# Six pieces of a copy in flight instead of three, row loads ahead of two stages, and one gather moved, in a graph-attention kernel

## What was changed

`copy_chunks` lets six pieces be in flight (`IN_FLIGHT`), on six semaphores. The gather of the first rows of the tiles and its store into `begin` leave the end of `weighted_scatter` and stand in `node_projections`, the gather ahead of its scatters and the store behind its last loads. The buffers and semaphores of the row loads of `node_hidden` and `node_output` are allocated ahead of the two joining passes, in two phases of their own, and `join_tiles` issues the loads of the first three supers (`AHEAD`) behind its own loads: three of xl for `node_hidden`; three of xl2 and three of x1 for `node_output`.

```diff
@@ -21,6 +21,8 @@
 M = 4
+IN_FLIGHT = 6
+AHEAD = 3
@@ -222,9 +224,10 @@
         to, frm = k["x1_chunks"][i]
-        if i >= 3:
-            eng.wait_ge(k["x1_copied"][i % 3], 16 * (i // 3))
-        eng.dma_start(to, frm).then_inc(k["x1_copied"][i % 3], 16)
+        c = i % IN_FLIGHT
+        if i >= IN_FLIGHT:
+            eng.wait_ge(k["x1_copied"][c], 16 * (i // IN_FLIGHT))
+        eng.dma_start(to, frm).then_inc(k["x1_copied"][c], 16)
@@ -663,14 +666,13 @@
         place_t = [ph.sb(f"place_t{q}", [P, NC, P], I32) for q in range(2)]
-        last_f, at_first = ph.sb("last_f", [P, R.tiles]), ph.sb("at_first", [P, NC], I32)
+        last_f = ph.sb("last_f", [P, R.tiles])
         dfirst, dlast = ph.sb("dfirst", [P, 512]), ph.sb("dlast", [k["h1"], 514])
...
         bank = [chain_ps, count_ps]
-        zeros, cleared, at_first_in = ph.sb("zeros", [P, pads[0].shape[1]]), ph.sem("cleared"), ph.sem("at_first_in")
+        zeros, cleared = ph.sb("zeros", [P, pads[0].shape[1]]), ph.sem("cleared")
         ends_in, values_out, values_in = ph.sem("ends_in"), ph.sems("values_out", 2), ph.sems("values_in", 2)
-        begin_in = ph.sem("begin_in")
         gathered, added = ph.sems("gathered", U), ph.sem("added")
@@ -699,15 +701,10 @@
                              values[whole * P:k["n"]].rearrange("(p o) -> p o", o=1)).then_inc(values_in[q], 16)
-            sp.wait_ge(at_first_in, 16 * NC)
-            for c in range(NC):
-                n = min(P, T - c * P)
-                sp.dma_start(k["begin"][0:1, c * P:c * P + n], at_first[0:n, c:c + 1]).then_inc(begin_in, 16)
             sp.wait_ge(ends_in, 32)
...
             sp.wait_ge(cleared, 16 * len(pads))
-            sp.wait_ge(begin_in, 16 * NC)
@@ -943,7 +940,7 @@
                     for i, copied in enumerate(k["x1_copied"]):
-                        pool.wait_ge(copied, 16 * ((k["x1_copies"] - i + 2) // 3))
+                        pool.wait_ge(copied, 16 * ((k["x1_copies"] - i - 1) // IN_FLIGHT + 1))
                 pool.wait_ge(s["sidx_ready"], t.n + 1)
@@ -954,13 +951,7 @@
             pipeline(pool, SETS, U, [(6, scatter), (1, gather)])
-            pool.wait_ge(values_out[1], 16 * NC)
-            for c in range(NC):
-                pool.indirect_dma_start(at_first[:, c:c + 1], None, rowv.rearrange("(v o) -> v o", o=1),
-                                        bass.IndirectOffsetOnAxis(k["first_dst_i"][:, c:c + 1], 0),
-                                        bounds_check=rowv.shape[0] - 1).then_inc(at_first_in, 16)
             pool.wait_ge(added, 16 * M * SETS)
-            pool.wait_ge(at_first_in, 16 * NC)
@@ -1036,7 +1027,7 @@
-def node_projections(nc, k, x1, w_parts, xl, xe):
+def node_projections(nc, k, x1, w_parts, xl, xe, rowv):
@@ -1075,6 +1066,7 @@
         s = {n: ph.sem(n) for n in names}
+        at_first, at_first_in, begin_in = ph.sb("at_first", [P, NC], I32), ph.sem("at_first_in"), ph.sem("begin_in")
         block = ctx.enter_context(nc.Block())
@@ -1095,8 +1087,13 @@
             pipeline(sp, R.tiles, UNROLL, [(0, R.first(load)), (19, R.final(store))], R.tiles - 1)
+            sp.wait_ge(at_first_in, 16 * NC)
+            for c in range(NC):
+                n = min(P, k["t"] - c * P)
+                sp.dma_start(k["begin"][0:1, c * P:c * P + n], at_first[0:n, c:c + 1]).then_inc(begin_in, 16)
             for q in range(U):
                 sp.wait_ge(stored[q], 16 * ((R.supers - q) // U + 1))
+            sp.wait_ge(begin_in, 16 * NC)
@@ -1211,6 +1208,10 @@
         def _(pool):
+            for c in range(NC):
+                pool.indirect_dma_start(at_first[:, c:c + 1], None, rowv.rearrange("(v o) -> v o", o=1),
+                                        bass.IndirectOffsetOnAxis(k["first_dst_i"][:, c:c + 1], 0),
+                                        bounds_check=rowv.shape[0] - 1).then_inc(at_first_in, 16)
             stage, scatter = row_scatters(nc, pool, at, scattered, lambda S, j: lr[S.q][:, j, F + H:2 * (F + H)],
@@ -1536,7 +1537,7 @@
-def join_tiles(nc, k, name, oute, H, weights=None):
+def join_tiles(nc, k, name, oute, H, weights=None, ahead=()):
@@ -1579,6 +1580,10 @@
             sp.wait_ge(ends_in, 16 * NC)
+            for q in range(AHEAD):
+                for table, buffers, arrived in ahead:
+                    ap, _ = k["rows"].dram(table, Tile(0, q * J, AHEAD * J, True), buffers[q].shape[2])
+                    sp.dma_start(buffers[q][:], ap).then_inc(arrived[q], 16)
@@ -1774,7 +1779,7 @@
-def node_hidden(nc, k, xl, oute, w_parts, xl2, xe2):
+def node_hidden(nc, k, xl, oute, w_parts, xl2, xe2, ls, l_in):
@@ -1786,7 +1791,6 @@
         b = combined_buffers(ph, U, H, oute.shape[1])
-        ls = [ph.sb(f"l{q}", [P, J, F]) for q in range(U)]
         mix = [ph.sb(f"mix{q}", [P, F]) for q in range(3)]
@@ -1798,7 +1802,7 @@
         hT, scaled = ph.ps("hT", [P, F]), ph.ps("scaled", [P, F])
-        l_in, stored, scattered = ph.sems("l_in", U), ph.sems("stored", U), ph.sems("scattered", U)
+        stored, scattered = ph.sems("stored", U), ph.sems("scattered", U)
         names = COMBINED + ("turned", "hT_ready", "hT1_ready", "hT2_ready", "op_ready",
@@ -1808,6 +1812,8 @@
                 S, w = Super(t), R.width(t)
+                if t.static and S.n < AHEAD:
+                    return
                 wait_count(sp, s["mixed"], S.start - (U - 1) * J)
@@ -1957,7 +1963,7 @@
-def node_output(nc, k, xl2, oute, x1, out):
+def node_output(nc, k, xl2, oute, x1, out, ls, l_in, xs, x_in):
@@ -1973,9 +1979,7 @@
         neg, own_ps = small[:, 0:R.tiles], own[:, 0:R.tiles].rearrange("p (t h) -> p t h", h=1)
-        ls = [ph.sb(f"l{q}", [P, J, F]) for q in range(U)]
-        xs = [ph.sb(f"x{q}", [P, J, F]) for q in range(U)]
-        l_in, x_in, stored = ph.sems("l_in", U), ph.sems("x_in", U), ph.sems("stored", U)
+        stored = ph.sems("stored", U)
         names = COMBINED + ("y_ready", "tables_ready")
@@ -2085,7 +2091,7 @@
              "lastidx": ph.sb("lastidx", [P, rows.tiles], I32), "neg": ph.sb("neg", [P, rows.tiles]),
-             "x1_copied": ph.sems("x1_copied", 3),
+             "x1_copied": ph.sems("x1_copied", IN_FLIGHT),
              "x1_copies": N // 400 + 1,
@@ -2132,15 +2138,20 @@
             early.close()
-            node_projections(nc, k, x1, w1, xl1, xr1)
+            node_projections(nc, k, x1, w1, xl1, xr1, rowv)
         edge_softmax(nc, k, "ed1", xl1, xr1, oute1, flags_d, ranks_d, k["a1"], H)
...
             w2 = halves(second, "w2_part", F1, F2 + 2)
-            join_tiles(nc, k, "join1", oute1, H, (W2l, W2r, w2, k["a2"], 1))
-            node_hidden(nc, k, xl1, oute1, w2, xl2, xr2)
+            given = Phase(nc, second, "given")
+            ls, l_in = [given.sb(f"l{q}", [P, J, F1]) for q in range(3)], given.sems("l_in", 3)
+            join_tiles(nc, k, "join1", oute1, H, (W2l, W2r, w2, k["a2"], 1), ((xl1, ls, l_in),))
+            node_hidden(nc, k, xl1, oute1, w2, xl2, xr2, ls, l_in)
         edge_softmax(nc, k, "ed2", xl2, xr2, oute2, flags_d, ranks_d, k["a2"], 1)
-        join_tiles(nc, k, "join2", oute2, 1)
-        node_output(nc, k, xl2, oute2, x1, out)
+        given = Phase(nc, ctx, "given2")
+        ls, l_in = [given.sb(f"l{q}", [P, J, D]) for q in range(5)], given.sems("l_in", 5)
+        xs, x_in = [given.sb(f"x{q}", [P, J, D]) for q in range(5)], given.sems("x_in", 5)
+        join_tiles(nc, k, "join2", oute2, 1, None, ((xl2, ls, l_in), (x1, xs, x_in)))
+        node_output(nc, k, xl2, oute2, x1, out, ls, l_in, xs, x_in)
```

## The computation

```python
loop = jnp.arange(x.shape[0])                  # N = 50000 nodes, D = 256
h = jnp.maximum(_layernorm(x, axis=-1), 0.0)
x = x + segment_sum(edge_weight[:, None] * h[dst], src, N)          # 50000 edges, sorted by dst
h = jnp.maximum(_layernorm(x, axis=-1), 0.0)
src, dst = concat([src, loop]), concat([dst, loop])

def gatv2_conv(x, Wl, Wr, att, bias, heads, ch, concat):
    xl = (x @ Wl).reshape(n, heads, ch)
    xr = (x @ Wr).reshape(n, heads, ch)
    g = xl[src] + xr[dst]
    e = jnp.einsum('ehc,hc->eh', leaky_relu(g, 0.2), att)
    p = jnp.exp(e - segment_max(e, dst)[dst])
    alpha = p / segment_sum(p, dst)[dst]
    out = segment_sum(alpha[:, :, None] * xl[src], dst, n)
    return (out.reshape(n, heads * ch) if concat else out.mean(axis=1)) + bias

h = relu(gatv2_conv(h, W1l, W1r, a1, b1, 4, 128, True))
x = x + gatv2_conv(h, W2l, W2r, a2, b2, 1, 256, False)
```

## Baseline

| what | value |
|---|---|
| time, median of 3 runs | 6363.96 us (6355.83 to 6369.61) |
| profiled execution, time | 6360.01 us |
| profiled execution, span | 6358.3 us |
| VectorE (DVE) busy | 5009.2 us (79%) |
| TensorE (PE) busy | 4633.6 us (73%) |
| GpSimd (POOL) busy | 3874.0 us (61%) |
| ScalarE (ACT) busy | 3841.6 us (60%) |
| DMA moved | 1365.06 MB, mean 215 GB/s |

### One profiled run, no edit

The page is one execution under the profiler, slowest core; times in us unless marked ns, Lnnn a source line. Parts: engine busy times, 40 slices in busy tenths (PEclk is TensorE's granted clock), DMA queues, the critical chain, the costliest instruction groups (busy, mean ns, idle before and its releaser), DMA issues. The chain is left out here.

```text
span 6358.3 us, 125894 instructions
## 1 busy us (share of the span) xinstructions
PE 4633.6 (73%) x25998; PEld 3875.2 (61%) x25998; DVE 5009.2 (79%) x20948; ACT 3841.6 (60%) x10322; POOL 3874.0 (61%) x3946
## 2 busy tenths in 40 slices
PE   1356565666999999978888859999999978881000
PEld 1244444445999999944444449999999955551000
DVE  3366666665888888889999959998999989994666
ACT  0122222224777777779999958888888854442333
POOL 1488888884333333344444448888888877775776
PEclk9677777778999999999999979999999999995555
DMA  7644444445666666589999955655555569997998
GB/s 235 178 81 81 81 81 81 81 81 121 215 222 217 212 220 221 207 304 352 352 348 348 336 185 198 203 184 195 178 190 174 178 206 290 292 288 254 326 314 278
DMA packets 689202, 1365.06 MB, mean 215 GB/s; under 512 B 104740, under 2 KB 315133, under 8 KB 688872
## 3 DMA queue, kind: packets, MB, share of 16 engines
q1 hardware_dynamic: 450456, 809.03, 39.0%
q0 software_dynamic: 226656, 500.50, 27.9%
q10 hardware_dynamic: 11824, 52.96, 2.2%
HBM read 862.14 MB, written 623.75 MB: 234 GB/s over the span
## 5 line engine op out<-in xcount | busy, mean ns | idle before, releaser
L1356 POOL DMA_INDIRECT ed_gl<-xl,ed_idx x784 | 834.0, 1064 | 625.7 <-ACT ed_v L1383 414.6
L1953 PE MATMUL np_op<-w_part,np_hTa 128*128 128x258 f32 x6256 | 1041.2, 288 | 43.9 <-DVE np_lr L1858 43.7
L1532 PE MATMUL ed_spread<-ed_xe,ed_pick 128*128 128x258 f32 x2352 | 738.1, 424 | 264.8 <-DVE ed_pick L1411 188.2
L1953 PEld LDWEIGHTS np_op<-w_part,np_hTa 128*128 128x128 f32 x6256 | 861.7, 190 | 69.7 <-issue 69.2
L1027 POOL DMA_INDIRECT xr<-np_lr,np_at x391 | 383.4, 980 | 804.1 <-ACT np_lr L1201 782.3
L1532 PEld LDWEIGHTS ed_spread<-ed_xe,ed_pick 128*128 128x128 f32 x2352 | 400.9, 196 | 680.4 <-DVE ed_pick L1411 466.8
L1239 PE MATMUL np_lp<-w_part,np_hTa 128*128 128x344 f32 x3128 | 771.9, 329 | 0.0
L952 POOL DMA_INDIRECT x<-l_sums,l_sidx x392 | 617.7, 1576 | 218.3 <-issue 187.7
L1367 ACT ACTIVATE ed_ab<-ed_g 128x512 f32<-128x512 f32 (+1 forms) x784 | 410.4, 524 | 376.6 <-DVE ed_g L1419 362.5
L1429 DVE CUSTOM_DVE_ANT_0 ed_ab<-ed_ab,kept_a,ed_g 128x128 f32<-128x128 f32 (+1 forms) x1960 | 635.9, 362 | 0.0
L719 ACT ACTIVATE l_sd<-l_mv,kept_eps 128x4 f32<-128x4 f32 x98 | 29.2, 298 | 1002.7 <-DVE l_mv L871 1002.7
(11 more groups left out here) (286 smaller groups left out, 13006.7 us busy)
## 6 DMA issues: line engine op xcount, KB each, us to landing
oute<-ed_out SPq DMA_DIRECT2D x49, 2080.0 KB
ed_xe<-xr SPq DMA_DIRECT2D x392, 258.0 KB
xl<-np_lr SPq DMA_DIRECT2D x65, 1548.0 KB
np_l<-xl SPq DMA_DIRECT2D x65, 1536.0 KB
ed_xe<-xr SPq DMA_DIRECT2D x392, 129.0 KB
oute<-ed_out SPq DMA_DIRECT2D x49, 1032.0 KB
xl<-np_lr SPq DMA_DIRECT2D x65, 774.0 KB
x<-in_x_dram SPq DMA_DIRECT2D x125, 400.0 KB, 4.5
```

The source lines that it names most:

```text
L1356: pool.indirect_dma_start(gl[t.slot % U][:].rearrange("p b w -> p (b w)"), None, xl, bass.IndirectOffsetOnAxis(idx[S.q][:, S.j:S.j + 1], 0 ...
L1532: ins = nc.tensor.matmul(spread[t.slot % 2][:, b, 0:WB], pick[t.slot % 3][:], xe_rows[c % 3][:, t.slot % 4, b, :], start=True, stop=True)
L1953: ins = nc.tensor.matmul(op[q][:, i, 0:G + 2], h[:, c * P:(c + 1) * P], w_parts[part][:, c, i, :], start=(n == 0), stop=(n == 3 * KC - 1))
```

## On the chip

New time over old: 0.9957, so close to no change.

The kernel after takes 6333.93 us (median of 5 runs, 6331.47 to 6335.09), the kernel before on the same chip 6359.25 us (median of 5, 6355.83 to 6369.61): 25.3 us less, a ratio of 0.9957 with a 95% interval of 0.9943 to 0.9971. The spans of the two profiled executions are 6358.3 and 6332.6 us, 25.7 us apart.

What follows compares the result with a forecast made beforehand. The prediction took GpSimd's first scatter to wait on a copy with DMA engines 0.87 busy, and the output stage as largely DMA bound. 20 + 7 + 8 + 2 - 3 = 34 us, 6364 to 6330 us, range 6311 to 6348.

Steps and rivals of the forecast that it cites:

- The copy: Copy of x into x1 before the first scatter: six pieces in flight fill the DMA engines, 176.86 to 154 us, counted as 20.
- The rival: Copy of x into x1: limited by memory, not pieces in flight, so only packets get longer; 6372 us, slower 0.03.
- One step of the copy's term: Sorting stages: some of their loads queue behind more copies, so 23 us saved is counted as 20 us.
- The moved gather: End of the scattering stage: without the read of the tiles' first rows the next stage starts some 7 us sooner.
- The early rows for the output stage: Second joining pass: six loads of 768 KB moved there, worth 14 us at the output stage's DMA rate, counted as 8 us.
- a half sentence: Second joining pass: the early row loads delay the join's own gathers by a few us.
- The early rows for the node stage: Node stage: paced by computation after its first gathers, so row loads issued in the joining pass save 2 us.
- Two more stage ends: Two more phase ends, for the lent buffers of the row loads, cost 3 us together.

## Looking back

### Why the prediction was right, and which of its terms were not

The time fell by 25.3 us, from 6359.25 to 6333.93 us; a fall of 34 us, from 6364 to 6330 us (6311 to 6348), had been forecast. The cause is the copy of x into x1: with six 400 KB pieces in flight instead of three, the first scatter, which waits for the whole copy, starts 23.0 us earlier, and the scatters behind it follow at the same pace (1255.5 and 1255.4 us from the first to the last). With the deeper copy alone the kernel took 26.6 us less than before (ratio 0.9959, 0.9945 to 0.9973); with all the rest of the change and three pieces in flight 3.4 us less (0.9994, 0.9984 to 1.0004).

**The copy: 20 us forecast, 23.0 us measured.** The forecast took the DMA engines' busy share of 0.87 as room and scaled the 176.86 us in which the last 106 pieces are issued to 154 us. They took 157.97 us, and the share rose to 1.00 between 150 and 200 us. A piece took 4.5 us from issue to landing with three in flight and 7.5 us with six. The rival, that memory limits the copy and the packets only get longer, was not what happened: the rate rose from 284 to 332 GB/s, in step with the busy share. With twelve the landing doubled to 15.2 us and the rate stayed at 331 GB/s, so six had filled the engines. The Trainium skill's page "DMA: Bandwidth & Descriptors", in the section "Anatomy of one DMA — SWDGE (gpsimd) path", puts most of a fixed time of about 2 us per transfer down to waiting until the last write is confirmed; it states this for transfers of GpSimd. A ring of three pieces that waits for such receipts would leave engines idle, which fits the 0.87; no run here shows the receipt by itself.

That the term came within 3 us of the measured one is in part luck. The 23.0 us are made up of 18.9 us that the last 106 pieces were issued faster (23 forecast), less 2.1 us that the last of them took longer to land, and 6.2 us by which their issue began sooner. Of the missing 4 us a stretch without pieces is the likely cause. SyncE may issue only 46 of the 126 pieces ahead of the scattering stage; with six in flight these have landed before that stage begins, and the DMA engines stand almost still, here in the kernel after (us, busy time of PE, PEld, DVE, ACT, POOL, clock, DMA share, GB/s):

```profile
100.00:105.00 5.00, 0.00 (x0) 0.00 (x0) 1.65 (x6) 0.02 (x1) 0.00 (x0) 1.00 0.17 58
```

With three pieces in flight the share was 0.86 in that window. The forecast's scaling knew of no such stretch, and no run moved pieces from one stage to the other to try it.

One step of the copy's term had the wrong sign. The forecast took 3 us off for loads of the sorting stages that would queue behind more copies. SyncE's first load of the columns, before:

```profile
46.77 0.36 SPq L525 DMA_DIRECT2D cols_raw_src<-ordered_src  x1
```

and after:

```profile
40.39 0.36 SPq L528 DMA_DIRECT2D cols_raw_src<-ordered_src  x1
```

The stage ahead of it ends 6.4 us sooner, since SyncE, which must issue eleven pieces in it (20.15 us before, 13.62 after), waits less for earlier ones. VectorE's wait for these loads is the same, before:

```profile
55.89 0.23 DVE L553 CAST cols_v_src<-cols_raw_src 128x128 f32<-128x128 int32 x1 [10.68 <-DMA cols_raw_prv<-ordered_dst]
```

after:

```profile
49.52 0.23 DVE L556 CAST cols_v_src<-cols_raw_src 128x128 f32<-128x128 int32 x1 [10.69 <-DMA cols_raw_prv<-ordered_dst]
```

and only with twelve pieces in flight does it grow, then by 4.1 us, and there the loads begin 4.1 us sooner still (36.25 us), so VectorE starts no later:

```profile
49.48 0.23 DVE L556 CAST cols_v_src<-cols_raw_src 128x128 f32<-128x128 int32 x1 [14.78 <-DMA cols_raw_prv<-ordered_dst]
```

**The moved gather: 7 us forecast, 4.1 us measured.** The forecast took four gathers and their store off the end of the scattering stage and left the rest of that end as it was. From the start of the last scatter to the first load of the next stage it took 16.0 us before and 11.9 after. What remained ends in a stretch without any transfer. The windows of the kernel after there (length, busy time of PE, PEld, DVE, ACT, POOL, clock, DMA share, GB/s):

```profile
1474.00:1476.00 2.00, 0.00 (x0) 0.00 (x0) 0.00 (x0) 0.00 (x0) 0.00 (x0) 0.50 0.78 73
1476.00:1478.00 2.00, 0.00 (x0) 0.00 (x0) 0.00 (x0) 0.00 (x0) 0.00 (x0) 0.50 0.00 0
1478.00:1480.00 2.00, 0.00 (x0) 0.00 (x0) 0.00 (x0) 0.00 (x0) 0.00 (x0) 0.50 0.00 0
1480.00:1482.00 2.00, 0.00 (x0) 0.00 (x0) 0.00 (x0) 0.00 (x0) 0.00 (x0) 0.50 0.00 0
```

The last bytes move by 1476 us, and the next stage begins at 1482.3: six microseconds of waiting for completions and of the stage's own end (semaphores cleared, engines joined), which had been reckoned at too little. Part of the wait had been hidden before. GpSimd must wait until the scatters of a set have landed; ahead of the last set this takes, in the kernel after:

```profile
1464.85 1.55 POOL L949 DMA_INDIRECT x<-l_sums,l_sidx  x1 [3.95 <-DMA x<-l_sums,l_sidx]
```

Behind the last set the four gathers, 5.1 us in the kernel before, ran during such a wait, and without them it is left. This is read from the trace; how the rest divides was not tried. The 4.1 us are seen in the profiles only: with the deeper copy the kernel took 6356.46 us without the moved gather and 6356.95 us with it.

**The early rows for the output stage: 8 us forecast, nothing measured.** This step failed. It read the stage's DMA share of 0.96 as its bound and priced 4.7 MB at 325 GB/s. The stage is paced by GpSimd: six gathers of a super, 1.0 us each with 0.3 us between them, and the copy of their indices make 8.7 us, and 65 supers of that are 565 us. From its first to its last gather it took 566.0 us before, 565.0 after, 565.0 without any early load, and 564.9 with 60 of its 768 KB row loads left out, though the DMA share fell to 0.68 there. A transfer taken out of it shortens nothing. The loads even cost 1 to 3 us, as the forecast had said in a half sentence: in the second joining pass the wait for the gathers of heads grew from 1.85 to 4.74 us (1.78 to 1.91 us in the three runs without early loads, 3.27 to 5.38 in the five with them), and the pass took 29.3 to 31.4 us in the runs with early loads, 28.0 to 28.4 in those without. The Trainium skill's page "DMA: Bandwidth & Descriptors", section "Queues, rings and completion order", says that each DMA engine goes round among the queues that have work for it, a packet at a time, so a small gather shares the engines with bulk loads of another queue. These 2.9 us fit that; the turns themselves no run here shows.

**The early rows for the node stage: 2 us forecast, 2.5 us measured at its start.** The gathers that its first differences wait for land sooner; the wait before:

```profile
3744.82 0.18 DVE L1693 TENSOR_TENSOR np_met<-np_agg,kept_neg 128x24 f32<-128x24 f32 x1 [7.22 <-DMA np_agg<-oute,np_at]
```

and after:

```profile
3716.10 0.18 DVE L1698 TENSOR_TENSOR np_met<-np_agg,kept_neg 128x24 f32<-128x24 f32 x1 [4.79 <-DMA np_agg<-oute,np_at]
```

From the first gather to the first mixing it took 16.2 and 16.3 us in the three kernels without early rows and 13.8 to 13.9 in those with them. The mixing behind it took 1368.5 to 1373.7 us in the profiles, with and without early rows, so whether 2.5 us reach the end can't be seen. They about balance what the second joining pass loses.

**Two more stage ends: 3 us forecast, not separable.** From the last gather to the end it took 17.7 us before, 18.9 to 19.2 us with the lent buffers, but 18.7 us in a kernel without them.

So the time fell for the reason given, the copy, and the sum was 9 us too large, mostly because one term read a busy share as a bound.

### What to carry to other kernels

When a chain of equal transfers waits for the third one before it and the DMA engines show 0.87, more in flight is worth about the idle share (18.9 of 176.9 us here); the landing time says when it is enough, as once the engines are full it only grows with the number in flight (4.5, 7.5 and 15.2 us here), and small transfers that share the engines wait longer too. Look also at where the pieces are issued: a faster copy finds the end of a stage whose code holds no further piece, and stands still there (a DMA share of 0.17 over 5 us). A DMA share of 0.95 doesn't make a stage DMA bound: lay its period beside the sum of each engine's instructions in one period (here 8.7 us of gathers on GpSimd), and look for the engine that has no slack. A transfer that is started early in another stage must be free there too, and what it delays there is to be paid at full price if that stage is a chain of single steps.

### What was not expected of the hardware

- Twelve pieces in flight were slower than six, with the first scatter at 227.1 us against 218.7 to 222.3 on the same chip. The stage ahead, which waits for its small stores to land, ends later (the first loads of the next one come at 110.95 us against 104.84 to 107.25), and until it does SyncE has no further piece to issue: the DMA share fell to 0.00 for 5 us there. With six in flight the copy runs dry at that point too (0.05 over 5 us in a run on the same chip), with three it doesn't (0.86 before the change).
- Six microseconds pass between the last moved bytes of the scattering stage and the first instruction of the next one.
- From the last mixing of the node stage to the second joining pass, almost all of it the second layer's edge stage, the profiles show 618 and 621 us on one chip and 635 to 641 on two others with the same code; no other stretch differs so. The DMA engines are at 0.91 to 0.97 there; they moved 273 and 281 GB/s in the two halves of the stretch in the kernel after, 268 and 271 in the kernel with the copy alone on another chip. Why is open.
